# Query, key and value projections of the narrow attention stages, issued as one item or as three items apart

### What does this kernel compute?

```python
# L0 attention, 16 heads of 8 channels: q, k, v = x @ W.T + b   (x: 512 x 128 an element)
x = layernorm(x + attn(x))          # "self"; energy / sqrt(128), softmax, @ v, @ Wp
# L0 cross attention, 16 heads of 8, over the context
q = x @ Wq.T + bq                   # 512 x 128 an element
k, v = ctx @ Wk.T + bk, ctx @ Wv.T + bv   # 154 x 128 an element
x = layernorm(x + xattn(q, k, v, mask))   # "cross"
# then a routed light/heavy local attention, and a second layer
# (block-causal attention, latent cross attention, mixture of 8 experts)
```

### What was edited?

`prep` gets a piece number k: piece 0 projects q, piece 1 k, piece 2 v. For the first self element the three pieces still stand one behind the other. For the second self element they are placed at 5.6, 8.6 and 11.2 of window 1, where the single item stood at 1.3; for the two cross elements at 3.4, 5.9 and 8.4 (plus 2.9) of the window where it stood at 3.4 (plus 2.9). On VectorE the low half of q is made in piece 1, and the low half of k, the scatter of v and, once, the conversion of the masks in piece 2. On ScalarE the high half of q is made in piece 0 and both copies of k in piece 1. The arithmetic and the instructions are the same.

```diff
@@ -484,7 +484,8 @@
                 beside_put(n + 2, late + 11.2, "end2", st, j)
                 if st is self_:
                     beside_put(n + 3, late + 1.4, "features", cross, j)
-                    beside_put(n + 3, late + 3.4, "prep", cross, j)
+                    for k, at in enumerate((3.4, 5.9, 8.4)):
+                        beside_put(n + 3, late + at, "prep", cross, j, k)
                 elif j < J - 1:
                     beside_put(n + 3, 1.4, "norm", light, j)
                     beside_put(n + 3, 2.4, "features", light, j)
@@ -493,8 +494,9 @@
                     beside_put(n + 4, 1.3, "normal", light, j)
                     beside_put(n + 4, 6.3, "value", light, j)
         for j in range(1, J):
-            beside_put(j, 1.3, "prep", self_, j)
-        order = [("warm", self_), ("prep", self_, 0), ("lay", self_, 0, 0), ("lay", self_, 0, 1)]
+            for k, at in enumerate((5.6, 8.6, 11.2)):
+                beside_put(j, at, "prep", self_, j, k)
+        order = [("warm", self_), *(("prep", self_, 0, k) for k in range(3)), ("lay", self_, 0, 0), ("lay", self_, 0, 1)]
         order += [what for _, what in sorted(beside, key=lambda e: e[0])]
         ring = {}
         ring_before = []
@@ -908,7 +910,7 @@
                         for _ in range(n):
                             pe.matmul(bk[:, :], ident_bf[:, :], ones_of[:, :, :].rearrange("p r c -> p (r c)"), start=True, stop=True, skip_group_check=True)
 
-                    def narrow(st, j):
+                    def narrow(st, j, piece):
 
                         weights_loaded(st)
                         w = w_self if st is self_ else w_cross
@@ -919,11 +921,15 @@
                             pe.wait_ge(tokens_loaded[j], 16 * TOKEN_LOADS)
                             wait_drained(("cross", "x_t", j))
                         n = S if st is self_ else C
-                        bk = fill(misc, (st.name, "q", j))
-                        pe.matmul(bk[:, :], w[:, 0, :], x_t[j][:, :], start=True, stop=True).then_inc(misc.ready, 1)
+                        if piece == 0:
+                            bk = fill(misc, (st.name, "q", j))
+                            pe.matmul(bk[:, :], w[:, 0, :], x_t[j][:, :], start=True, stop=True).then_inc(misc.ready, 1)
+                            return
                         ln = narrow_lane(st, j)
-                        bk = fill(ln, (st.name, "k", j))
-                        pe.matmul(bk[:, 0:n], w[:, 1, :], src, start=True, stop=True).then_inc(ln.ready, 1)
+                        if piece == 1:
+                            bk = fill(ln, (st.name, "k", j))
+                            pe.matmul(bk[:, 0:n], w[:, 1, :], src, start=True, stop=True).then_inc(ln.ready, 1)
+                            return
                         bk = fill(ln, (st.name, "v", j))
                         for k in range(T if st is self_ else 1):
                             mm = pe.matmul(bk[:, k * P:(k + 1) * P], src[:, k * P:(k + 1) * P], w[:, 2, :], start=True, stop=True)
@@ -1550,18 +1556,25 @@
                         keep(xkv_t[j], NKV, scale=col(GH))
                         keep(hot_qt[j])
 
-                    def narrow(st, j):
+                    def narrow(st, j, piece):
                         m = J * (st is cross) + j
                         n = S if st is self_ else C
-                        act.wait_ge(misc.free, misc.at[st.name, "q", j])
-                        if m:
-                            act.wait_ge(halves_made, 2 * m)
-                        act.activation(q_halves[m % 2][:, 0, :], q_full, ACT.Copy).then_inc(high_made, 1)
+                        if piece == 2:
+                            return
+                        if piece == 0:
+                            prep_high(st, j, m)
+                            return
                         ln = narrow_lane(st, j)
                         bk = drain(ln, (st.name, "k", j))
                         bias = col(BK1 if st is self_ else BK2)
                         act.activation(k_halves[m % 2][:, 0, 0:n], bk[:, 0:n], ACT.Identity, bias=bias)
                         act.activation(k_full[:, 0:n], bk[:, 0:n], ACT.Identity, bias=bias).then_inc(ln.free, 1)
+
+                    def prep_high(st, j, m):
+                        act.wait_ge(misc.free, misc.at[st.name, "q", j])
+                        if m:
+                            act.wait_ge(halves_made, 2 * m)
+                        act.activation(q_halves[m % 2][:, 0, :], q_full, ACT.Copy).then_inc(high_made, 1)
 
                     def lay(st, n, side):
                         w = C if st is cross and side else S
@@ -1778,13 +1791,18 @@
                         dve.memset(qx[64:128, 2 * half, :], 0.0)
                         dve.memset(qx[0:64, 2 * half + 1, :], 0.0).then_inc(qx_zeroed, 1)
 
-                    def narrow(st, j):
+                    def narrow(st, j, piece):
+
                         m = J * (st is cross) + j
                         n = S if st is self_ else C
-                        bk = drain(misc, (st.name, "q", j))
-                        dve.tensor_scalar(q_full, bk[:, :], col(BQ1 if st is self_ else BQ2), Q_SCALE[st.name], ALU.add, ALU.mult).then_inc(misc.free, 1)
-                        dve.wait_ge(high_made, m + 1)
-                        dve.tensor_tensor(q_halves[m % 2][:, 1, :], q_full, q_halves[m % 2][:, 0, :], ALU.subtract).then_inc(halves_made, 1)
+                        if piece == 0:
+                            bk = drain(misc, (st.name, "q", j))
+                            dve.tensor_scalar(q_full, bk[:, :], col(BQ1 if st is self_ else BQ2), Q_SCALE[st.name], ALU.add, ALU.mult).then_inc(misc.free, 1)
+                            return
+                        if piece == 1:
+                            dve.wait_ge(high_made, m + 1)
+                            dve.tensor_tensor(q_halves[m % 2][:, 1, :], q_full, q_halves[m % 2][:, 0, :], ALU.subtract).then_inc(halves_made, 1)
+                            return
                         ln = narrow_lane(st, j)
                         dve.wait_ge(ln.free, ln.at[st.name, "k", j])
                         dve.tensor_tensor(k_halves[m % 2][:, 1, 0:n], k_full[:, 0:n], k_halves[m % 2][:, 0, 0:n], ALU.subtract).then_inc(halves_made, 1)
```

### What does the profiler show before the change?

The page is one execution under the profiler, slowest core; times in us unless marked ns, Lnnn a source line. Parts: engine busy times, 40 slices in busy tenths (PEclk is TensorE's granted clock), DMA queues, the critical chain, the costliest instruction groups (busy, mean ns, idle before and its releaser), DMA issues. The chain is left out here.

```text
span 2244.1 us, 33158 instructions
## 1 busy us (share of the span) xinstructions
PE 1979.2 (88%) x12808; PEld 850.8 (38%) x12808; DVE 1290.1 (57%) x2673; ACT 885.0 (39%) x1492; POOL 855.2 (38%) x1130
## 2 busy tenths in 40 slices
PE   7988767899999998979889877678999999989798
PEld 2332445444433332325523324454444333323255
DVE  5654784466666546525546547844666665465254
ACT  2654433243434433422135544332434344334221
POOL 3420321144446665650023203211444466657500
PEclk8999888899999999989969998889999999999899
DMA  3000000100001000000030000001000010000000
GB/s 113 1 1 1 1 1 1 45 1 1 1 1 57 1 1 1 1 1 1 7 116 1 1 1 1 1 1 45 1 1 1 1 57 1 1 1 1 1 1 10
DMA packets 24401, 27.03 MB, mean 12 GB/s; under 512 B 2885, under 2 KB 20398, under 8 KB 23726
## 3 DMA queue, kind: packets, MB, share of 16 engines
q1 hardware_dynamic: 24238, 24.83, 3.5%
HBM read 23.77 MB, written 1.05 MB: 11 GB/s over the span
## 5 line engine op out<-in xcount | busy, mean ns | idle before, releaser
L1881 DVE TENSOR_REDUCE peaks<-psum 128x2 f32<-128x1024 f32 (+3 forms) x320 | 308.1, 972 | 271.0 <-PE psum L1312 185.7
L1537 ACT ACTIVATE arena<-psum 128x1024 f32<-128x1024 f32 (+2 forms) x288 | 281.1, 976 | 286.8 <-PE psum L1342 286.7
L1361 PE MATMUL psum<-arena,v_arena 128*64 128x512 f32 (+4 forms) x1280 | 300.0, 556 | 0.4
L1893 DVE RECIPROCAL hx<-psum 128x512 f32<-128x512 f32 x64 | 214.9, 3357 | 112.2 <-PE psum L1375 112.2
L2212 POOL TENSOR_TENSOR arena<-arena 128x512 f32<-128x512 f32 x192 | 239.4, 1268 | 60.0 <-ACT arena L1537 55.4
L1337 PE MATMUL psum<-qk 64*128 64x512 f16 (+4 forms) x1920 | 233.7, 349 | 14.9 <-DVE qk L1867 6.8
L2224 POOL TENSOR_TENSOR o_arena<-o_arena,hx 128x512 f32<-128x512 f32 x64 | 81.3, 1271 | 391.2 <-DVE hx L1893 391.2
L1312 PE MATMUL psum<-qk 64*128 64x512 f16 (+4 forms) x2304 | 209.8, 301 | 8.9 <-DVE qk L1871 7.9
L1826 DVE TENSOR_REDUCE peaks<-psum 128x4 f32<-128x616 f32 (+2 forms) x160 | 149.6, 946 | 98.6 <-PE psum L983 44.7
L2173 POOL TENSOR_SCALAR arena<-arena,rden 128x128 f32<-128x128 f32 (+1 forms) x160 | 84.5, 528 | 312.2 <-DVE rden L1919 312.0
L2147 POOL TENSOR_TENSOR rstd<-ve,neg_half 128x4 f32<-128x4 f32 x40 | 40.7, 1018 | 358.3 <-DVE ve L1737 351.3
(11 more groups left out here) (301 smaller groups left out, 3407.0 us busy)
## 6 DMA issues: line engine op xcount, KB each, us to landing
w_b<-in_w_e SPq DMA_DIRECT2D x4, 1024.0 KB, 7.0
w_b<-in_w_qkv SPq DMA_DIRECT2D x2, 1536.0 KB, 9.3
w_a<-in_w_kv SPq DMA_DIRECT2D x2, 1024.0 KB, 6.4
x_t<-in_x_t SPq DMA_DIRECT2D x4, 256.0 KB, 3.0
x<-in_x SPq DMA_DIRECT2D x4, 256.0 KB
w_a<-in_w_kvl SPq DMA_DIRECT2D x2, 512.0 KB, 4.5
w_b<-in_w_o SPq DMA_DIRECT2D x2, 512.0 KB, 10.5
w_a<-in_w_ql SPq DMA_DIRECT2D x2, 512.0 KB, 3.5
```

The lines of the kernel that those rows point to most:

```text
L1361: mm = pe.matmul(sums_bank[64 * h:64 * h + 64, q0:q1], v_wide[0:rows_, k, P * p + 64 * h:P * p + 64 * h + 64], dense[n % 2][0:rows_, h, at ...
L1537: act.activation(dense[n % 2][0:rows_, :, c0:c1], psum[0:rows_, at:at + 2, 0:c1 - c0], ACT.Exp).then_inc(duo_exp, 1)
L1881: ins = dve.tensor_reduce(dst, src, AXX, ALU.max, negate=True)
L1893: dve.reciprocal(share[n % 2], bk[:, :]).then_inc(misc.free, 1)
```

### How fast was the old version?

| | before |
|---|---|
| time, median of 3 (lowest, highest) | 2240.5 us (2237.87, 2257.58) |
| profiled execution, its time and its span | 2245.67 us, 2244.1 us |
| granted TensorE clock, mean of the span | 0.936 |
| TensorE busy | 1979.2 us (88%) |
| VectorE busy | 1290.1 us (57%) |
| ScalarE busy | 885.0 us (39%) |
| GpSimd busy | 855.2 us (38%) |

### What was expected?

TensorE was taken to set the pace: 13.8 us of idle time, 13 us of self clock and a cross dip of 1 us a turn made 29 us; less 8, 21 us, so 2220 us, likely 2206 to 2237.

### Did it help?

Change in run time: -0.9%.

The changed kernel takes 2228.47 us (median of 12 runs, 2222.24 to 2234.91) beside 2249.39 us for the kernel before on the same chip (12 runs, 2237.87 to 2258.13): ratio 0.991, 95% interval 0.9887 to 0.9932, or about 20 us less. The profiled executions have spans of 2220.6 and 2244.1 us. In another session the same pair gave 0.9899 (0.987 to 0.9927).

The account below looks back on a forecast made before the run.

Parts of the forecast that it names:

- Waits of the self item: Second self element: k matmul waits 2.35 us for q's drain, v matmul 1.36 us for k's; 3.7 us a turn recoverable.
- new waits: First self window: TensorE would meet late VectorE's backlog as waits for score slots; within 3 us a turn subtracted.
- the hold-up by late copies: Value piece of the self element: copies and mask conversion precede the next quad's peaks; within the same 3 us a turn.
- Clock after the self item: After the self element's gap the clock stands at 0.50 for about 18 us; recovering it gives about 6.5 us a turn.
- Cross elements: Two cross elements: waits 3.2 us a turn, clock dip 1 us a turn, less 1 us a turn for remaining waits.

### Why was the forecast nearly right, and which of its terms were not?

**The main cause.** The item that projected q, k and v of the second self element at one go made TensorE wait and bunched the work of VectorE and ScalarE; the granted clock fell to its half level of 1.2 GHz there and stayed there for 20 us in one turn of the loop and 24 us in the other, although TensorE was busy 17.66 of the 18 us from 36 to 54 us. With the three projections spread over the window, and the work of the quads of heads between them, half clock lasted 10 us in each turn of one trace, 3 and 10 us in another, and 0 and 3 us in that of a kernel with the self item alone split. Splitting the self item alone gave a ratio of 0.992 (0.9892 to 0.9948), nearly the whole of 0.991; splitting the cross items alone gave 0.9977 (0.995 to 1.0003). That splitting the self item shortens the half clock and that this is where the time goes is shown; that the bunching on VectorE is what brings the clock down is argued below and not shown by itself.

**How much is clock and how much is wait.** Times of the self stage are taken up to the fifth crest, the projection of row maxima that comes once for each quad of heads in every kernel; the fifth closes the stretch into which the second element is projected. In the first turn TensorE's waits between 20 and 60 us added up to 4.7 us before and to 2.5 and 3.2 us in two traces of the changed kernel: 1.5 to 2.2 us less. The self stage was 5.7 and 7.7 us shorter. What is left, 3.5 and 6.2 us, is most of the gain and came from the clock; half of the time by which half clock shrank, 5.1 and 8.5 us, is the most that it can have been. In the second turn half clock shrank by 14 us in both traces, worth at most 6.8 us, and the stage by 6.7 and 6.5 us. The mean granted clock from 28 to 86 us rose from 0.82 to 0.91 and 0.97; with the self item alone apart it was 1.00, and the stage 9.1 us shorter, where 58 us x 0.18 = 10.4 us is the most that the clock can have cost. Over whole executions the clock can account for all of the gain: in the second session the median of the mean granted clock was 0.942 in 8 runs of the changed kernel and 0.932 in 17 of that before, so the part of the span that was not granted (one less the clock, times the span) came to 129 and 153 us, 24 us apart, beside medians 22 us apart; that, too, is the most that the clock can have cost.

**The total: right, in part by luck.** The forecast was 21 us less than before; the ratio says 20 us, and 22 in a second session. The forecast of 2220 us started from a lower median of before (2240.5 us; on the chip of the comparison it was 2249.39), and the measured 2228.47 us lies inside its range. But its terms put 14.4 us into the self stage and 6.4 us into the cross stage. The two traces of the changed kernel show 12.4 and 14.2 us in the first, 1.4 us won and 0.7 us lost in the second, and 9.8 and 5.7 us in parts of the kernel that the forecast left out. These last made up in the traces for what the cross stage didn't give.

**Waits of the self item, 3.7 us a turn, less new waits and the hold-up by late copies, 3 us together: right in kind.** Both waits are gone, and waits for VectorE's backlog (0.65 us for the crest, 0.15 and 0.29 us for buffers that scores go into) and for an exponential (0.71 us) took their place. TensorE's waits fell by 1.5 to 2.2 us in the first turn, where the forecast had 0.7 us net.

**Clock after the self item, 6.5 us a turn: nearly right, for a reason that was too simple.** The forecast tied the half clock to the gap, read its length as about 18 us in either turn, and took it to vanish with the gap. It lasted 20 and 24 us, and in both traces of the changed kernel the clock fell in that window still, 1.5 to 2.3 us before the first of the three projections in every turn, so not behind a wait in the item, and came back sooner. That the stretch was longer than read and that a part of it stayed roughly cancel, which is luck. The gain was 3.5 to 6.2 us in the first turn. That the gap alone was not the lever was shown by three kernels with the item still whole. With dummy matmuls in the waits the clock fell at 41 instead of 34 us (ratio 0.9966, 0.9935 to 0.9998); with the keys in a bank of their own, and the waits at 1.5 us, it was at half for 34 us (0.9993); with the item moved to the place of its first piece, its keys waited 0.9 instead of 2.35 us, half clock lasted 34 us, and the kernel was no faster (1.003). What they share is that VectorE does its five operations of the item one behind the other, so that a crest or a buffer for scores behind it comes 0.7 to 1.9 us late. No kernel spread VectorE's work alone, and with the keys in a bank of their own the clock had fallen at 33.6 us, when the late crest had been waited for only since 33.45 us; so this reading is argued and not shown. The Trainium skill, page "TensorE: Matmul & The Clock Gate", section "A second HAM failure mode: psum-queue depth-cycling", says that frequent micro-idles of TensorE between groups of matmuls can make its clock go back and forth. By that rule short waits count as well as long gaps. The traces agree in part: with the self item split and the cross items whole the clock fell at about 98.7 us behind waits of only 0.94 and 0.85 us, but in the kernel before it stayed at 1.00 behind 0.85 and 0.76 us of the same item.

**Cross elements, 3.2 us a turn net: the term that was too large in the traces.** The waits did vanish, but the stage gave 0 and 1.4 us in the two turns of the first trace of the changed kernel, and -2.1 and 1.4 us in those of the second, while the clock dipped at other times (0.75 from 86 to 92 us, or 0.78 from 134 to 158 us). With the cross items alone apart the stage gave 2.4 and 1.4 us, and the ratio of 0.9977 stands for 5 us with an interval from nothing to 11 us, so the 6.4 us of the forecast aren't excluded. Their other effect was not foreseen: with the self item apart and the cross items whole, the profiled execution, the slowest of seven, lost 8 us in the cross stage of its first turn and 15 us in that of the second, by 20 and 41 us of half clock behind the first cross item. How often that happens wasn't counted; the medians, 2231.91 and 2228.47 us, were taken in different sessions.

**Outside these stages.** The first pair of traces differs by another 10 us there, which the forecast did not have. Most of it isn't shown to be the change's: the 7.8 us between cross stage and second turn were absent in the second trace of the same kernel. For the 2.0 and 5.7 us at the end of the two traces, whether they are chance is open, since the kernel before has one trace.

**What stays open.** Why the clock comes back after 3, 10, 20 or 34 us isn't settled; TensorE was busy 87, 95, 98 and 95% of the time in these stretches.

### What carries over to other kernels?

When several engines walk through one list of work, an item that hands one buffer to and fro makes the engine with the most work wait, and its bunched work on the others delays the items behind it; cut it and put other work between the pieces. Count what the item does to TensorE's granted clock as well: here that was worth 1.6 times the saved wait in one trace (3.5 beside 2.2 us) and four times in another (6.2 beside 1.5 us). Removing only the visible wait, with a second bank, dummy work or another place, gave little or nothing (ratios 0.9993, 0.9966 and 1.003).

### What was not expected of the hardware?

At half clock TensorE stayed at half for long stretches of full work: busy 15.00 of 15 and 14.64 of 15 us at 0.50, from 1215 to 1245 us, in the kernel with the self item split and the cross items whole. Some of the changed kernel's dips came at different times in two executions of the same program (at 86 to 92 us in one and not in the other), while another, at about 175 to 178 us, stood in both; its 12 runs spread over 2222.24 to 2234.91 us, with mean clocks of 0.946 to 0.936.
